# A ring of three PSUM banks for scores and transposes, and the value product moved within the attention step

### What is the reference?

```python
xn = _layernorm(x, axis=-1)
# attention: q, k, v are projections of xn, as [8, 16 heads, 512, 16]
scores = jnp.einsum('bhqd,bhkd->bhqk', q, k) / np.sqrt(D)
weights = jax.nn.softmax(scores, axis=-1)
out = jnp.einsum('bhqk,bhkd->bhqd', weights, v)
out = out.transpose(0, 2, 1, 3).reshape(B, T, C) @ Wo.T + bo
x = x + out + ffn(xn)      # ffn: top-2 of 8 experts
```

### What was edited?

The two banks of `st_ps` and `misc` become one ring of three banks, which key-major scores, transposes and output projections take in turn, each waiting for the release of the entry that held its bank before. The one pair of semaphores for `misc` becomes a pair for each kind of use. In a step `attend` comes first and works two key tiles behind the scores, with the probabilities in four slots. MT and OT come one step later in a unit, and the output projection takes two uses of two token tiles instead of four of one. The buffer of the probabilities takes the place of the gate and up weights' low halves, which are done with by then.

```diff
 PLAN = {
-    (0, 1): ["MT"], (0, 3): ["OT"], (0, 5): ["NT0"], (0, 7): ["NT1"],
-    (1, 1): ["MT"], (1, 3): ["OT"], (1, 4): ["WO0"], (1, 5): ["WO1"], (1, 6): ["WO2"], (1, 7): ["WO3"],
-    (2, 1): ["MT"], (2, 3): ["OT"],
-    (3, 1): ["MT"], (3, 3): ["OT"],
+    (0, 2): ["MT"], (0, 4): ["OT"], (0, 6): ["NT0"], (0, 7): ["NT1"],
+    (1, 2): ["MT"], (1, 4): ["OT"], (1, 6): ["WO0"], (1, 7): ["WO1"],
+    (2, 2): ["MT"], (2, 4): ["OT"],
+    (3, 2): ["MT"], (3, 4): ["OT"],
 }
+RING = 3
...
+def ring_order(kind):
+    out = []
+    for g in range(G):
+        for i in range(STEPS):
+            out += [(g, 2 * i), (g, 2 * i + 1)] + [(g, name) for name in uses(kind, g, i)]
+    return out
+
+RING_BANK = {entry: n % RING for n, entry in enumerate(ring_order("mid"))}
...
+def ring_before(kind, entry):
+    here = ring_order(kind)
+    for other in reversed(here[:here.index(entry)]):
+        if RING_BANK[other] == RING_BANK[entry]:
+            return other, 0
...
-        probs = sb("probs", [P, 2, HG * T])
+        probs = sb("probs", [P, TT, HG * T])
...
-        st_ps = ctx.enter_context(nc.psum_tensor("st_ps", [P, 2, T], F32))
+        st_ps = ctx.enter_context(nc.psum_tensor("st_ps", [P, RING, T], F32))
         o_ps = ctx.enter_context(nc.psum_tensor("o_ps", [P, T], F32))
-        misc = ctx.enter_context(nc.psum_tensor("misc", [P, T], F32))
+        misc = st_ps[:, 2, :]
...
 # TensorE
+            def ring_turn(b, kind, entry):
+                other, back = ring_before(kind, entry)
+                ...
+                if name == "MT":
+                    pe.wait_ge(mt_free, u + 2)
+                elif name == "OT":
+                    pe.wait_ge(ot_free, u)
+                ...
+                else:
+                    wait_if(pe, exp_done, NS * G * b + (NS * (g - G * back) + name + 1))
...
-            def score_t(u, g, n):
-                wait_if(pe, exp_done, NS * u + (n - 1))
-                pe.matmul(st_ps[:, r, :], stack[...], stack[...]).then_inc(st_full, 1)
+            def score_t(b, kind, g, n):
+                ring_turn(b, kind, (g, n))
+                pe.matmul(st_ps[:, RING_BANK[(g, n)], :], stack[...], stack[...]).then_inc(st_full, 1)
...
-                        score_t(u, g, 2 * i)
-                        score_t(u, g, 2 * i + 1)
+                        if i >= 4:
+                            attend(u, g, i // 2 - 2, i % 2)
+                        elif kind != "first" or g > 0:
+                            attend(u - 1, (g - 1) % G, i // 2 + 2, i % 2)
+                        score_t(b, kind, g, 2 * i)
+                        score_t(b, kind, g, 2 * i + 1)
                         if ahead:
                             for n, k in pairs_ahead(kind, g, i):
                                 score_pair(u + n, (g + n) % G, k)
-                        if i >= 2:
-                            attend(u, g, i // 2 - 1, i % 2)
-                        elif kind != "first" or g > 0:
-                            attend(u - 1, (g - 1) % G, TT - 1, i)
                         for name in uses(kind, g, i):
                             use(b, kind, g, name)
 # ScalarE
-                            if n == 4 and (kind != "first" or g > 0):
+                            if n == 6 and (kind != "first" or g > 0):
                                 out_copy(u - 1)
                             act.wait_ge(st_full, NS * u + (n + 1))
                             if j == 0:
-                                wait_if(act, av_done, TT * u + (t - 1))
-                            act.activation(probs[:, t % 2, ...], st_ps[:, n % 2, :], ACT.Exp, ...)
+                                wait_if(act, av_done, TT * u + (t + 1 - TT))
+                            act.activation(probs[:, t, ...], st_ps[:, RING_BANK[(g, n)], :], ACT.Exp, ...)
```

More of the change, by code:

```diff
@@ L52 @@
 PLAN = {
-    (0, 1): ["MT"], (0, 3): ["OT"], (0, 5): ["NT0"], (0, 7): ["NT1"],
-    (1, 1): ["MT"], (1, 3): ["OT"], (1, 4): ["WO0"], (1, 5): ["WO1"], (1, 6): ["WO2"], (1, 7): ["WO3"],
-    (2, 1): ["MT"], (2, 3): ["OT"],
-    (3, 1): ["MT"], (3, 3): ["OT"],
-}
-EPI = ["OT", "NT0", "NT1", "WO0", "WO1", "WO2", "WO3"]
-LAST_BATCH = {"NT0", "NT1", "WO0", "WO1", "WO2", "WO3"}
+    (0, 2): ["MT"], (0, 4): ["OT"], (0, 6): ["NT0"], (0, 7): ["NT1"],
+    (1, 2): ["MT"], (1, 4): ["OT"], (1, 6): ["WO0"], (1, 7): ["WO1"],
+    (2, 2): ["MT"], (2, 4): ["OT"],
+    (3, 2): ["MT"], (3, 4): ["OT"],
+}
+EPI = ["OT", "NT0", "NT1", "WO0", "WO1"]
+LAST_BATCH = {"NT0", "NT1", "WO0", "WO1"}
+RING = 3
 def uses(kind, g, i):
@@ L73, in uses @@
     return out
[L76 to L86, removed]
-    if kind == "first":
[L88 to L94, removed]
+def ring_order(kind):
[5 more added lines that the diff above has]
+RING_BANK = {entry: n % RING for n, entry in enumerate(ring_order("mid"))}
+if len(RING_BANK) % RING == 1:
+    RING_BANK[ring_order("mid")[-1]] = 1
+def ring_before(kind, entry):
[3 more added lines that the diff above has]
+            return other, 0
+    if kind == "first":
+        return None, 0
+    for other in reversed(ring_order("mid")):
+        if RING_BANK[other] == RING_BANK[entry]:
+            return other, 1
 def lora_attention_moe(nc, x, wqT, wkT, wvT, woT, bq, bk, bv, bo, aq, bqT, av, bvT, rw, rb, wg, wu, wd, cst, out):
@@ L183, in lora_attention_moe @@
         stack = sb("stack", [P, G, 2, HP * T], F32R)
-        wgu_lo = sb("wgu_lo", [P, E, CC, 2 * C], F32R)
+        with nc.sbuf_tensor("wgu_lo", [P, E, CC, 2 * C], F32R) as wgu_lo:
+            pass
+        probs = sb("probs", [P, TT, HG * T])
         v_st = sb("v_st", [P, TT, C])
         v_aug = sb("v_aug", [P, G, TT, HG, 32])
-        with nc.sbuf_tensor("wd_lo", [P, E, CC, C], F32R) as wd_lo:
-            pass
-        probs = sb("probs", [P, 2, HG * T])
+        wd_lo = sb("wd_lo", [P, E, CC, C], F32R)
         staged = v_aug[:, :, :, :, :].rearrange("p g t h d -> p (g t h d)")
@@ L220, in lora_attention_moe, with bank_of @@
         s_ps = ctx.enter_context(nc.psum_tensor("s_ps", [P, 4, T], F32))
-        st_ps = ctx.enter_context(nc.psum_tensor("st_ps", [P, 2, T], F32))
+        st_ps = ctx.enter_context(nc.psum_tensor("st_ps", [P, RING, T], F32))
         o_ps = ctx.enter_context(nc.psum_tensor("o_ps", [P, T], F32))
-        misc = ctx.enter_context(nc.psum_tensor("misc", [P, T], F32))
-        p_ps, a_xt_ps, v_ps = s_ps[:, 0:2, :], s_ps[:, 2:4, :], st_ps
+        misc = st_ps[:, 2, :]
+        p_ps, a_xt_ps, v_ps = s_ps[:, 0:2, :], s_ps[:, 2:4, :], st_ps[:, 0:2, :]
         rt_ps, rk_ps = o_ps, misc
         prep_ps = [misc, o_ps, p_ps[:, 0, :], p_ps[:, 1, :]]
[L229 to L236, removed]
+        gu_ps, dn_ps, xt_ps, ht_ps = s_ps[:, 0:2, :], s_ps[:, 2:4, :], st_ps[:, 0:2, :], [o_ps, misc]
+        epi_banks = {"OT": misc, "NT0": s_ps[:, 0, :], "NT1": s_ps[:, 1, :], "WO0": s_ps[:, 2, :], "WO1": s_ps[:, 3, :]}
+        def bank_of(kind, g, name):
+            if kind == "start":
+                return misc
+            return epi_banks[name] if kind == "epi" else st_ps[:, RING_BANK[(g, name)], :]
         w_in, staged_in, whi_done, wlo_done = sems("w_in", "staged_in", "whi_done", "wlo_done")
@@ L256, in lora_attention_moe @@
         ht_full, hT_done, dn_full, y_done = sems("ht_full", "hT_done", "dn_full", "y_done")
-        misc_full, misc_free = sems("misc_full", "misc_free")
+        mt_full, ot_full, nt_full, wo_full = sems("mt_full", "ot_full", "nt_full", "wo_full")
+        mt_free, ot_free, nt_free, wo_free = sems("mt_free", "ot_free", "nt_free", "wo_free")
         stack_in = [sem(f"stack_in{g}") for g in range(G)]
@@ L369, in load_stack, with load_max @@
                         sp.dma_start(dst, src).then_inc(stack_in[g], 16)
-            def load_max(b, g, freed):
-                sp.wait_ge(misc_free, freed)
+            def load_max(b, g):
+                sp.wait_ge(mt_free, G * b + g + 1)
                 for r in range(2):
@@ L458, in expert_step @@
                 if c == -2:
-                    load_max(0, 0, 1)
+                    load_max(0, 0)
                 if c >= 1:
@@ L479, in load_res, with store_out @@
                 sp.dma_start(res, rows_of(x, d)).then_inc(res_in, 16)
-            def store_out(d, freed):
-                sp.wait_ge(misc_free, freed)
+            def store_out(d):
+                sp.wait_ge(wo_free, 2 * d + 2)
                 if not isinstance(d, int):
@@ L499, in max_of_next @@
                 def max_of_next(g):
-                    load_max(b if g < 3 else b + 1, (g + 1) % G, misc_before(b, kind, g, "MT") + 1)
+                    load_max(b if g < 3 else b + 1, (g + 1) % G)
                 def next_stack(g):
@@ L514, in attention @@
                 if kind != "first":
-                    store_out(b - 1, misc_before(b, kind, 1, "WO3") + 1)
+                    store_out(b - 1)
                 max_of_next(2)
@@ L525, in _ @@
             batches(sp, attention)
[L526 to L529, removed]
+            for n in range(2):
```

(86 more changed lines are left out.)

### What does the profiler show before the change?

How to read it: one execution, slowest core, us unless ns; L and a number is a source line. 1 busy time by engine, 2 the same in 40 slices (tenths; PEclk the granted TensorE clock), 3 DMA queues, 4 the chain that set the end, 5 groups by cost and what they waited for, 6 DMA issues and landing times.

```text
span 881.9 us, 18655 instructions
## 1 busy us (share of the span) xinstructions
PE 785.2 (89%) x5074; PEld 444.6 (50%) x5075; DVE 604.8 (69%) x1257; ACT 424.1 (48%) x865; POOL 256.4 (29%) x311
## 2 busy tenths in 40 slices
PE   3867677674799999996799999999999999999997
PEld 2644444451688888885333443433434334343343
DVE  5655545447477777774688888788887878878841
ACT  0222222220233333332257767677676776767764
POOL 4354444333000000000035305308053170531713
PEclk9988888886799999999569999999999999999999
DMA  5377777676333333336353524445335453454310
GB/s 185 110 229 215 222 219 202 199 204 207 94 102 101 103 101 105 101 101 138 90 104 81 144 63 98 117 111 129 76 97 119 110 134 70 97 122 106 85 50 24
DMA packets 86200, 109.43 MB, mean 124 GB/s; under 512 B 12276, under 2 KB 61462, under 8 KB 86166
## 3 DMA queue, kind: packets, MB, share of 16 engines
q1 hardware_dynamic: 79446, 91.71, 38.1%
q0 software_dynamic: 6144, 16.79, 7.7%
q10 hardware_dynamic: 576, 0.52, 0.2%
HBM read 63.36 MB, written 45.09 MB: 123 GB/s over the span
## 4 chain that ended last, share of the span: by engine, by line
PE 71%; DMA 15%; DVE 5%; SPq 5%; ACT 2%; issue 2%; POOL 0%; ACTq 0%; POOLq 0%; DVEq 0%
PE st_ps L717 18%; PE s_ps L673 17%; PE o_ps L729 16%; DMA qk_scr<-qk_lo 14%; PE s_ps L629 7%; PE misc L620 3%; PE misc L612 2%; PE st_ps L657 2%; SPq L354 2%; SPq L369 2%; DVE qk_lo L916 1%; ACT qk_hi L799 1%; DVE work L910 1%; PE misc L616 1%; PE o_ps L688 1%
## 5 line engine op out<-in xcount | busy, mean ns | idle before, releaser
L1089 DVE TENSOR_REDUCE nmax<-s_ps 128x2 f32<-128x1024 f32 x256 | 311.5, 1223 | 64.3 <-PE s_ps L629 63.7
L868 ACT ACTIVATE probs<-st_ps 128x512 f32<-128x512 f32 x512 | 278.0, 595 | 137.1 <-PE st_ps L717 124.6
L717 PE MATMUL st_ps<-stack 50*128 50x512 f32 x512 | 182.7, 509 | 1.6 <-DMA stack<-nmax_lo 0.8
L729 PE MATMUL o_ps<-probs,v_aug 128*32 128x256 f32 x2048 | 167.8, 400 | 0.4
L629 PE MATMUL s_ps<-stack 48*128 48x512 f32 x512 | 137.4, 447 | 8.6 <-issue 5.4
L717 PEld LDWEIGHTS st_ps<-stack 50*128 50x128 f32 x512 | 69.3, 188 | 120.6 <-ACT probs L868 93.0
L1186 POOL COPY v_aug<-v_st 128x256 f32<-128x256 f32 x32 | 12.6, 400 | 344.4 <-DMA v_st<-v_scr 211.0
L673 PE MATMUL s_ps<-wgu_hi,qk_hi 128*128 x288 | 104.2, 402 | 0.7 <-DVE qk_hi L1099 0.7
L729 PEld LDWEIGHTS o_ps<-probs,v_aug 128*32 128x32 f32 x2048 | 41.0, 109 | 94.0 <-issue 64.5
L827 ACT ACTIVATE work<-s_ps 128x256 f32<-128x256 f32 x72 | 27.6, 384 | 118.7 <-PE s_ps L673 118.7
L1163 POOL DMA_INDIRECT xg_scr<-work,pos_b x64 | 66.0, 1032 | 64.0 <-DVE pos_b L959 45.9
(11 more groups left out here) (150 smaller groups left out, 1030.6 us busy)
## 6 DMA issues: line engine op xcount, KB each, us to landing
stack<-qk_scr SPq DMA_DIRECT2D x128, 128.0 KB, 3.0
work<-xg_scr SPq DMA_DIRECT2D x72, 128.0 KB, 2.1
yg_scr<-work SPq DMA_DIRECT2D x72, 128.0 KB, 1.7
work<-in_x SPq DMA_DIRECT2D x16, 512.0 KB, 4.1
qk_scr<-qk_hi SPq DMA_DIRECT2D x32, 256.0 KB
qk_scr<-qk_lo SPq DMA_DIRECT2D x32, 256.0 KB
stack<-qk_scr SPq DMA_DIRECT2D x128, 64.0 KB, 3.1
v_scr<-work SPq DMA_DIRECT2D x8, 512.0 KB
```

The source lines that it names most:

```text
L717: pe.matmul(st_ps[:, r, :], stack[rows, g, 1, T * j + P * t:T * j + P * t + P], stack[rows, g, 0, T * j:T * j + T], start=True, stop=True) ...
L729: last = pe.matmul(o_ps[32 * j:32 * j + 32, n:n + T // 2], v_aug[:, g, t, j, :], probs[:, t % 2, T * j + n:T * j + n + T // 2], start=(t = ...
L868: act.activation(probs[:, t % 2, T * j:T * j + T], st_ps[:, n % 2, :], ACT.Exp, scale=float(D) ** -0.5).then_inc(exp_done, 1)
L1089: dve.tensor_reduce(nmax[:, g % 2, :, k], s_ps[:, h:h + 2, :], X, ALU.max, negate=True).then_inc(max_done, 1)
```

### How fast was the old version?

| what | before |
|---|---|
| median of 3 executions | 888.29 us (887.39 to 895.51) |
| the profiled execution | 884.07 us, span 881.9 us |
| TensorE matmul busy | 785.2 us (89% of the span) |
| VectorE busy | 604.8 us (69%) |
| ScalarE busy | 424.1 us (48%) |
| mean granted TensorE clock, share of full speed | 0.936 |

### What was predicted before the run?

In attention every engine waits on a short loop of scores and exponentials, with TensorE (1.26 us) and VectorE (1.223 us) as step floors. Of at most 128 x 0.46 = 59 us, half, about 30 us, returns: 858 us, range 838 to 880.

### What happened to the run time?

The edit saved 4.1% of the run time.

The kernel takes 852.74 us (median of 5, 849.22 to 870.34) against 888.29 us. The ratio is 0.9587, with a 95% interval of 0.9524 to 0.9651: 4.1% faster, 36.7 us of 888.29. The ratio leaves out executions more than 1.5% above the fastest of their kernel, here the one of 870.34 us. The profiled execution took 857.44 us, with a span of 855.3 us, and is thus one of the longer ones of its kernel.

What follows compares the result with a forecast made beforehand.

Steps and rivals of the forecast that it cites:

- The wait that goes: Attention, odd steps on TensorE: a third score bank removes the wait for the exponential two back, 0.46 us per odd step.
- upper bound of 59 us: Attention, 256 steps: the most the change can return, 128 x 0.46 = 59 us.
- half, 30 us: Attention: about 30 us expected of at most 59, with two engines near their floors and queues one or two deep.
- feared the ring: Attention: a bank a transpose holds until VectorE finishes the reduction ahead blocks a score three entries later; no separate size.
- Its other fear: Attention: copying the value product out of its one bank delays an exponential and the next product; no separate size.
- VectorE as a second floor: Attention: VectorE's reduction, 1.223 us, bounds a step from below beside TensorE's 1.26; VectorE is busy 41.30 of 50 us.
- The strongest way to the other side: Attention: some 80 ring uses each cost TensorE a 1.223 us reduction, 98 us in all, about 927 us; slower had chance 0.07.
- The longer tail: After the last step: two key tiles of value product instead of one, about 1 us, inside the forecast.

### Why was the prediction right?

**Main cause.** The third bank for key-major scores is the gain. With two banks for scores and everything else of the change kept, the kernel took 884.16 us, 0.9972 (0.9933 to 1.0012) of the time before. With the three banks kept and the value product put back in its old place it took 858.48 us, 0.9650 (0.9578 to 0.9723), beside 0.9587 (0.9524 to 0.9651) for the whole. With both put back it took 890.44 us, 1.0010 (0.9980 to 1.0040). At full clock a batch, the 32 steps of one sequence, took 54.99 us before, 49.79 with the whole change, 54.42 with the two banks, 50.06 with the old place and 54.59 with both put back. So the move of the value product is worth 0.27 us a batch beside the ring.

**The wait that goes.** The prediction read in the trace before that every second step of TensorE takes 1.72 us instead of 1.26 because a score must wait for the exponential two back, and that a third bank takes this 0.46 us away. That was right, though not for every second step. The mean step, transposes included, went from 1.719 to 1.556 us. The mechanism can be read from three rows of the kernel before, where two scores were written at 650.01 us:

```profile
650.62 0.60 ACT L868 ACTIVATE probs<-st_ps 128x512 f32<-128x512 f32 x1 [0.70 <-PE st_ps L717]
650.62 1.08 ACT L868 ACTIVATE probs<-st_ps 128x512 f32<-128x512 f32 x2 [0.70 <-PE st_ps L717]
...
651.76 0.18 PEld L717 LDWEIGHTS st_ps<-stack 50*128 50x128 f32 x1 [0.30 <-ACT probs L868]
```

The first row shows the first exponential, the second one both. The first ends 1.21 us after the scores started, the second about 1.70 us after. TensorE is back at 651.27, after 1.26 us, but its second score needs the bank of the second exponential and starts at 651.76. With a third bank that score needs the first exponential instead, which ends about 0.5 us sooner, before TensorE is back. The Trainium skill's page "Perfetto Trace Analysis", in its section "Matmuls", asks that independent groups of matmuls rotate through banks so that the emptying of one overlaps the next. This case agrees: a score's share of the chain of work fell from 0.320 to 0.242 us. But the kernel's eight banks were all in use before too, 4 + 2 + 1 + 1; what counted was which work could take which bank.

**The size, the step that was off.** From an upper bound of 59 us (128 times 0.46) the prediction took half, 30 us, by judgement and not from a row; the medians moved by 36 us, and that the two are so near is in part luck. The bound was too high, since 14 of a batch's 32 steps had the wait, not 16: a step with a part of the output projection behind it took 2.29 us, a dense 1.23 and the projection's 1.06, and its scores were not spread.

```profile
513.11 0.50 PE L717 MATMUL st_ps<-stack 50*128 50x512 f32 x2
...
515.40 0.50 PE L717 MATMUL st_ps<-stack 50*128 50x512 f32 x2
```

And more than half came back: above a dense step and the transposes' and projections' own time a batch had about 6.8 us of waits before (54.99 - 32 x 1.24 - 8.56) and has 2.0 after (49.79 - 32 x 1.24 - 8.16). With 5.2 us gained in each of eight batches it would be 41.6 us; in the two profiled executions the attention, first to last exponential, went from 443.7 to 409.5 us, 34.2 less. What is missing lies in the first batch, which took 62.7 us before and 65.2 after. It starts at half clock, where TensorE's own step is 2.16 us and a third bank has nothing to give: its second unit, at half clock throughout, took 19.0 us with the whole change and 19.0 with the old banks and the old order. The half clock lasted 30 us of the attention before and 44 after. The 14 us more cost about 14 x (1 - 1.556/2.16) = 4 us, an estimate from those rows; with the old banks and order, where it also lasted 44 us, the first batch took 66.4 us, 3.7 more than before.

**What is not recovered.** The transposes take a bank of the ring out of turn, so both scores behind one of them again wait for the exponential two back. Behind a transpose of the outputs its own 0.58 us covers this; behind one of the maxima, as at 649.93 us, the scores are spread over 0.81 us instead of 0.50, and such a step takes 1.55 us in the mean.

```profile
649.93 0.28 PE L634 MATMUL st_ps<-consts,nmax 128*16 128x128 f32 x1
...
650.71 0.81 PE L752 MATMUL st_ps<-stack 50*128 50x512 f32 x2
```

The other longer step is the last of a batch, 1.81 us in the mean, since the ring's 76 entries are not a multiple of three. The prediction feared the ring for another reason, banks held until VectorE finishes the reduction ahead. That was wrong. With the reduction cut from 1226 to 694 ns VectorE idled 116 of 300 us before its reductions instead of 20.6, and 193 steps were done instead of 194. Its other fear, the copy of the value product out of its one bank, shows as a wait of TensorE only with the value product in its old place, 8.1 us in those 300.

**VectorE as a second floor.** The prediction gave VectorE's 1.223 us a step as nearly the same floor as TensorE's 1.26. As a number it stands, as a limit of the steady stretch it did not show, as the shorter reduction says. It did show in the first unit, which has two reductions a step: with the shorter reduction that unit took 18.5 us instead of 22.1. The transposes and output projections, which are on no floor of the prediction, make 0.26 of the 0.32 us between a dense step of 1.24 us and the mean of 1.556; the waits that stay make 0.06.

**The strongest way to the other side**, 80 uses that each make TensorE wait a whole reduction and a time of 927 us, did not come, for the reason just given. The longer tail, set at 1 us, cost 0.7: from the last exponential's start to the end it took 12.1 us before and 12.8 after.

**The profiled execution** shows 26.6 us, less than the medians: 34.2 of the attention, less the 0.7 of the tail and 6.9 by which the attention began later, at 433.0 us instead of 426.1. Over all six profiles that start lay between 423.2 and 433.0 us with no order among the kernels, so those 6.9 us are not put down to the change.

### What carries over to other kernels?

Count the buffers between two engines in round trips: time from the start of the writes to the end of the last read, here 1.70 us, against the time until the writer returns to that buffer, here 1.26. Where the second is shorter, one bank more can pay, and the sign in a trace is a producer whose steps alternate between dense and stretched while its consumer idles at the same time. A single bank kept for rare uses could be lent to the busy ring at little cost here, since entering it out of turn shortens the lead of the two scores behind it alone. See also that the ring's length divides what passes through it in one round of the loop.

### What did the runs show of the hardware?

The granted clock fell to half (1.2 of 2.4 GHz) in the pause of some 10 us ahead of the attention, in which TensorE waits for a VectorE copy that waits for DMA, and stayed there for long although TensorE soon shows as busy throughout. How long differed from one profile to the next. Windows of the kernel before (length, busy time and count of PE, PEld, DVE, ACT, POOL, then granted clock, DMA share, GB/s):

```profile
415.00:420.00 5.00, 0.00 (x0) 0.00 (x0) 0.00 (x0) 0.00 (x0) 0.00 (x0) 0.53 1.08 168
...
445.00:450.00 5.00, 5.00 (x32) 1.64 (x34) 4.75 (x8) 2.18 (x5) 0.00 (x0) 0.50 0.01 2
...
454.00:456.00 2.00, 2.00 (x14) 0.54 (x11) 1.70 (x2) 1.09 (x2) 1.39 (x3) 0.50 1.14 248
456.00:458.00 2.00, 2.00 (x17) 0.96 (x15) 1.36 (x3) 0.96 (x2) 1.70 (x2) 0.95 1.04 150
```

and of the kernel with the old order and the ring, where the clock rose at 454 us, fell again at 458 us after TensorE had waited 1.26 us for a reduction, and stayed at half until 485 us:

```profile
420.00:425.00 5.00, 0.00 (x0) 0.00 (x0) 0.00 (x0) 0.00 (x0) 0.00 (x0) 0.52 1.09 166
...
456.00:458.00 2.00, 0.74 (x8) 0.29 (x10) 1.97 (x4) 1.55 (x4) 0.79 (x4) 0.95 0.01 4
458.00:460.00 2.00, 2.00 (x13) 0.69 (x13) 1.97 (x4) 0.00 (x0) 1.70 (x2) 0.50 0.80 234
...
480.00:485.00 5.00, 5.00 (x32) 2.11 (x28) 2.77 (x5) 2.02 (x4) 4.64 (x3) 0.50 0.01 2
485.00:490.00 5.00, 5.00 (x56) 1.82 (x48) 4.63 (x5) 3.88 (x8) 2.35 (x1) 0.99 0.31 84
```

From the first exponential to lasting full clock it took about 30 us before, 44 after, and 55 in the kernel last shown. With the difference between a step of 2.16 and one of 1.56 us such differences are worth several microseconds, an estimate; how much of the spread between executions of one kernel they make is not shown, since each kernel has one profile.

A reduction of half the length took 694 ns instead of 1226, so about 162 ns of either (2 x 694 - 1226) would not depend on the length, an estimate that takes the rest to grow in proportion.
